# Routed experts on sorted tiles, and the second cross-attention's key side computed for all batches at once

### Which function is being tuned?

```python
# layer 0, experts: 16 experts of 256 -> 128 -> 256, two of them per token
h1 = jnp.einsum('th,ehi->tei', x, w_up)
a = relu2(h1) * combine[:, :, None]          # combine is zero but for the token's two experts
routed = jnp.einsum('tei,eih->th', a, w_down)
shared = relu2(hidden_states @ shared_up) @ shared_down
return routed.reshape(orig_shape) + shared
...
# layer 1, attention: 32 heads of 8; x is layernormed, (x - m) / sqrt(v + eps)
q = x @ Wq.T
k_raw = context @ Wk.T
v_raw = context @ Wv.T
...
q = _rmsnorm(q)                              # t * rsqrt(mean(t * t over the head) + 1e-6)
k = _rmsnorm(k)
scores = jnp.einsum('bhnd,bhmd->bhnm', q, k) * scale
```

### What was edited?

The routed experts no longer run over all tokens. The router's choices are counted by matmuls with triangular and all-one matrices (`rank`); each token's two rows get a slot in a list sorted by expert, in which each expert's part is rounded up to whole tiles of 128 rows, 31 tiles at most. GpSimd scatters the normalised tokens with 16 indirect DMAs into `sorted_x` in DRAM (set to zero before, by ScalarE's DMAs during the first attention). Each tile is loaded, transposed, and goes through its own expert, whose number is read into registers; ScalarE copies the up weights by that number into a fixed buffer. The result goes to `sorted_y`, from which GpSimd gathers each token's two rows with 16 indirect DMAs, and VectorE adds them with their weights. The normalised tokens are kept, all eight batches, in buffers of the first attention.

The second attention's keys of all batches are projected, normalised and split beside the scatters and the tiles, two batches at a time. Its queries are made from x less its mean, without the division by the root of the variance: the query's own norm gets an epsilon scaled by that variance (`eps_v`) instead. The slots of that attention hold only the query side, and their loops are unrolled.

```diff
+TILES = 2 * TOK // P + NE - 1
+TILE_PAIRS = (TILES + 1) // 2
+IN_DEPTH = 6
+OUT_DEPTH = 4
...
+        sorted_x = nc.dram_tensor("sorted_x", (TILES * P, D), F32, kind="Internal").ap()
+        sorted_y = nc.dram_tensor("sorted_y", (TILES * P, D), F32, kind="Internal").ap()
...
+        def tile_x(n):
+            k = n % IN_DEPTH
+            return prob[k // 2][:, (k % 2) * 2 * D:(k % 2 + 1) * 2 * D]
...
-        B_USES = ([("xT", b) for b in range(B_EARLY)] + [("wm",), ("lgT", 0)]
-                  + [("xT", b) for b in range(B_EARLY, NB)] + [("lgT", 1), ("lg",)])
-        BLOCKS = list(range(NE, NCH)) + list(range(NE))
...
-        C_PRO = [("xT", 0), ("cT", 0), ("qk", 0), ("v", 0), ("qkT", 0), ("xT", 1), ("cT", 1), ("qk", 1), ("xT", 2),
-                 ("qkT", 1), ("cT", 2), ("qk", 2)]
-        C_AFTER = 4
+        C_PRO = [("v", 0), ("xT", 0), ("q", 0), ("xT", 1), ("qT", 0), ("q", 1), ("xT", 2), ("qT", 1), ("q", 2)]
         C_STEPS = 4
-        AHEAD = {"v": 1, "o": -1, "xT": 3, "cT": 3, "qk": 3, "qkT": 2}
+        AHEAD = {"v": 1, "o": -1, "xT": 3, "q": 3, "qT": 2}
...
+            def load_pair(n):
+                if n >= IN_DEPTH:
+                    sp.wait_ge(t_full, n - IN_DEPTH + 1)
+                sp.dma_start(used(tile_x(n), n).rearrange("p (t d) -> p t d", d=D), pair_rows(sorted_x, n)
+                             ).then_inc(tile_in[n % IN_DEPTH], 16)
...
+            def store_pair(n):
+                sp.wait_ge(y_out, n + 1)
+                sp.dma_start(pair_rows(sorted_y, n), used(tile_y(n), n).rearrange("p (t d) -> p t d", d=D)
+                             ).then_inc(y_stored[n % OUT_DEPTH], 16)
...
+            sp.wait_ge(scattered, 16 * 2 * NB)
+            for n in range(IN_DEPTH):
+                load_pair(n)
+            for n in range(TILE_PAIRS):
+                if n + IN_DEPTH < TILE_PAIRS:
+                    load_pair(n + IN_DEPTH)
+                store_pair(n)
+                if n in (9, 12):
+                    keys_c_to_dram(n // 12)
...
+                elif use[0] == "rank":
+                    up(0, 3)
+                    down(0, 2)
+                    up(1, 0)
+                    down(0, 3)
+                    up(1, 1)
+                    down(1, 0)
+                    up(1, 2)
+                    down(1, 1)
+                    pe.wait_ge(const_ready, 2)
+                    pe.wait_ge(misc_free, u)
+                    h16 = hot16[:].rearrange("p b e -> p (b e)")
+                    nc.tensor.matmul(bank[:, 0:P], before[:], h16, start=True, stop=False, skip_group_check=True)
+                    for s in range(1, NB):
+                        nc.tensor.matmul(bank[:, s * NE:P], ones16[:], h16[:, 0:P - s * NE], start=False,
+                                         stop=(s == NB - 1), skip_group_check=True)
+                    for b in range(NB):
+                        last = nc.tensor.matmul(bank[:, P:P + NE], ones16[:], hot16[:, b, :], start=(b == 0),
+                                                stop=(b == NB - 1), skip_group_check=True)
+                    last.then_inc(misc_full, 1)
+                    up(1, 3)
+                    down(1, 2)
+                    down(1, 3)
                 elif use[0] == "wm":
...
-            for g in range(2, NCH):
-                if g + 1 < NCH:
-                    up(0, g + 1)
-                else:
-                    up(1, 0)
-                down(0, g)
...
+            def turn(n):
+                pe.wait_ge(tile_in[n % IN_DEPTH], 16 * times_of(n % IN_DEPTH, n + 1, IN_DEPTH))
+                if n >= 2:
+                    pe.wait_ge(t_done, n - 1)
+                for t_ in range(len(tiles_of(n))):
+                    for f in range(2):
+                        last = nc.tensor.transpose(psum[:, 6 + n % 2, (2 * t_ + f) * P:(2 * t_ + f + 1) * P],
+                                                   tile_x(n)[:, (2 * t_ + f) * P:(2 * t_ + f + 1) * P], eye[:])
+                last.then_inc(t_full, 1)
+            def tile_up(n):
+                pe.wait_ge(t_done, n + 1)
+                pe.wait_ge(w_done, n + 1)
+                if n >= 2:
+                    pe.wait_ge(r_done, n - 1)
+                for t_ in range(len(tiles_of(n))):
+                    for f in range(2):
+                        last = nc.tensor.matmul(psum[:, n % 2, t_ * P:(t_ + 1) * P],
+                                                tile_w(n, t_)[:, f * P:(f + 1) * P],
+                                                tile_xT(n)[:, (2 * t_ + f) * P:(2 * t_ + f + 1) * P],
+                                                start=(f == 0), stop=(f == 1))
+                last.then_inc(u_full, 1)
+            def tile_down(n, experts):
+                pe.wait_ge(s_done, n + 1)
+                if n >= 2:
+                    pe.wait_ge(y_out, n - 1)
+                for t_, tile in enumerate(tiles_of(n)):
+                    w = wdn[:, bass.ds(experts[tile], 1), :].rearrange("p o d -> p (o d)")
+                    last = nc.tensor.matmul(psum[:, 2 + n % 2, t_ * D:(t_ + 1) * D],
+                                            act2[n % 2][:, t_ * P:(t_ + 1) * P], w, start=True, stop=True)
+                last.then_inc(d_full, 1)
...
+            experts = owners_on(mybir.EngineType.PE)
+            turn_keys(0)
+            turn_keys(1)
+            pe.wait_ge(k_scaled, CTX_PAIRS)
+            pe.wait_ge(y_free, 2)
+            for n in range(-2, TILE_PAIRS):
+                if n + 2 < TILE_PAIRS:
+                    turn(n + 2)
+                if 0 <= n + 1 < TILE_PAIRS:
+                    tile_up(n + 1)
+                if n >= 0:
+                    tile_down(n, experts)
+                if n in (4, 7):
+                    turn_keys(2 + n // 7)
...
+            def zero_rows(first, n):
+                act.dma_start(sorted_x[first * P:(first + n) * P, :].rearrange("(t p) d -> p t d", p=P),
+                              zero_row[:].unsqueeze(1).broadcast_to((P, n, D))).then_inc(zeros_out, 16)
...
+            def take_weights(n):
+                if n >= 2:
+                    act.wait_ge(u_full, n - 1)
+                for t_, tile in enumerate(tiles_of(n)):
+                    w = wup[:, :, bass.ds(experts[tile], 1), :].rearrange("p f o i -> p f (o i)")
+                    last = nc.scalar.copy(tile_w(n, t_).rearrange("p (f i) -> p f i", f=2), w)
+                last.then_inc(w_done, 1)
...
+            pool.wait_ge(zeros_out, 16 * 4)
+            pool.wait_ge(misc_free, A_END + B_USES.index(("rank",)) + 1)
+            for b in range(NB):
+                for k in range(2):
+                    nc.gpsimd.indirect_dma_start(sorted_x, row_of(k, b), ffn_x(b), None).then_inc(scattered, 16)
+            def gather(b):
+                for k in range(2):
+                    nc.gpsimd.indirect_dma_start(gather_buf(b, k), None, sorted_y, row_of(k, b)
+                                                 ).then_inc(gathered[b], 16)
...
+            def third_c(b):
+                pool.wait_ge(mid_done, NB + b + 1)
+                take_third(nc.gpsimd, b % 2, 0)
+            for r in range(OUT_DEPTH):
+                pool.wait_ge(y_stored[r], 16 * times_of(r, TILE_PAIRS, OUT_DEPTH))
+            for b in range(6):
+                gather(b)
+            third_c(0)
+            for b in (6, 7):
+                gather(b)
+            for b in range(1, NB):
+                third_c(b)
...
+                    ahead, count_ = bank[:, 0:P].rearrange("p (b e) -> p b e", e=NE), bank[:, P:P + NE]
+                    per = [P, 2, NB, NE]
+                    steps.then(nc.vector.tensor_scalar(pages[:, 0, :], count_, float(P - 1), None, ALU.add))
+                    steps.then(nc.vector.tensor_scalar(pages[:, 1, :], pages[:, 0, :], 7, None,
+                                                       ALU.logical_shift_right))
+                    nc.vector.memset(page_end[:, 0:1], 0.0)
+                    steps.then(nc.vector.tensor_tensor_scan(page_end[:, 1:NE + 1], pages[:, 1, :], pages[:, 1, :], 0.0,
+                                                            ALU.add, ALU.max))
+                    steps.then(nc.vector.scalar_tensor_tensor(
+                        out=hot_t[:], in0=page_end[:, 0:NE].unsqueeze(1).broadcast_to((P, NB, NE)), scalar=float(P),
+                        in1=ahead, op0=ALU.mult, op1=ALU.add))
+                    steps.then(nc.vector.tensor_tensor(picked[:], hot_all[:], hot_t[:].unsqueeze(1).broadcast_to(per),
+                                                       ALU.mult))
+                    steps.then(nc.vector.tensor_reduce(slot_f[:].unsqueeze(2),
+                                                       picked[:].rearrange("p k b e -> p (k b) e"), AX_X, ALU.add))
+                    nc.vector.tensor_copy(slots[:], slot_f[:]).then_inc(misc_free, 1)
...
+            def take_turned(n):
+                dve.wait_ge(t_full, n + 1)
```

(199 more changed lines are left out.)

358 lines of the change are left out of this document (219 added, 139 removed).

### Where does the old version spend its time?

One profiled execution on the slowest core, in us unless ns is written; L12 is line 12 of the kernel. 1 busy time (PEld: TensorE's weight loads), 2 busy tenths in 40 slices (PEclk: granted clock), 3 DMA queues, 4 the chain that ended last, 5 costly groups with the idle time before them and its releaser, 6 DMA issues.

```text
span 456.1 us, 7584 instructions
## 1 busy us (share of the span) xinstructions
PE 370.1 (81%) x2754; PEld 221.5 (49%) x2754; DVE 324.0 (71%) x890; ACT 175.4 (38%) x237; POOL 66.2 (15%) x154
## 2 busy tenths in 40 slices
PE   5167887888676679999999999999676797396895
PEld 4023443434333234656666666766444565253453
DVE  7887789898886472864456267677877667869684
ACT  1203655665656412333333423343444344351001
POOL 1323544463422000000000001010000111100000
PEclk9755899999999889999999999999989778886999
DMA  7672486678500300000000000513055525530011
GB/s 243 177 221 72 128 246 218 155 225 245 163 18 13 138 0 1 0 0 2 0 0 1 0 0 3 161 58 105 1 162 162 151 82 153 170 96 0 1 47 46
DMA packets 62371, 41.81 MB, mean 92 GB/s; under 512 B 3968, under 2 KB 60160, under 8 KB 62336
## 3 DMA queue, kind: packets, MB, share of 16 engines
q1 hardware_dynamic: 58240, 34.55, 25.8%
q10 hardware_dynamic: 4096, 6.79, 4.7%
HBM read 26.71 MB, written 14.42 MB: 90 GB/s over the span
## 4 chain that ended last, share of the span: by engine, by line
PE 51%; DVE 32%; issue 6%; POOL 4%; DMA 3%; ACT 2%; SPq 1%; DVEq 0%; POOLq 0%
PE psum L631 14%; PE psum L644 14%; DVE mx L1178 7%; PE psum L719 4%; PE psum L619 3%; PE psum L491 3%; PE psum L542 2%; PE psum L506 2%; DVE rope_ab L1167 2%; PE psum L757 2%; DVE stats L1149 1%; DVE rs_a L1139 1%; DVE rs_a L1138 1%; PE psum L827 1%; PE psum L843 1%
## 5 line engine op out<-in xcount | busy, mean ns | idle before, releaser
L1178 DVE TENSOR_REDUCE mx<-psum 128x2 f32<-128x512 f32 x128 | 81.1, 683 | 14.5 <-PE psum L506 13.1
L1385 DVE SCALAR_TENSOR_TENSOR xall<-psum,comb,xall 128x256 f32<-128x256 f32 x128 | 53.1, 478 | 41.5 <-PE psum L644 41.1
L884 ACT ACTIVATE prob<-psum 128x1024 f32<-128x1024 f32 x64 | 63.9, 1023 | 44.9 <-PE psum L527 44.9
L644 PE MATMUL psum<-wdn,act 128*128 128x256 f32 x320 | 75.5, 379 | 0.7 <-DVE xall L1382 0.7
L631 PE MATMUL psum<-xnT,wup 128*128 128x512 f32 x160 | 75.9, 598 | 0.0
L644 PEld LDWEIGHTS psum<-wdn,act 128*128 128x128 f32 x320 | 60.7, 190 | 25.9 <-issue 19.2
L946 ACT ACTIVATE rel<-psum 128x512 f32<-128x512 f32 x40 | 23.9, 598 | 95.8 <-PE psum L631 95.8
L343 POOL TENSOR_TENSOR parts<-qk_rest,parts 128x512 bf16<-128x512 f32 x15 | 17.4, 1157 | 227.3 <-ACT parts L972 224.0
L506 PE MATMUL psum<-kstk,qstk 64*128 64x256 bf16 x256 | 27.8, 299 | 21.8 <-DVE mx L1178 12.0
L1002 ACT ACTIVATE prob<-psum 128x1024 f32<-128x1024 f32 x32 | 32.6, 1025 | 25.4 <-PE psum L741 25.4
L542 PE MATMUL psum<-prob,vt 128*32 128x256 f32 x512 | 36.7, 399 | 5.8 <-ACT prob L884 4.7
(11 more groups left out here) (156 smaller groups left out, 470.4 us busy)
## 6 DMA issues: line engine op xcount, KB each, us to landing
qstk<-stack_scratch SPq DMA_DIRECT2D x32, 256.0 KB, 4.0
kstk<-stack_scratch SPq DMA_DIRECT2D x30, 256.0 KB, 4.4
stack_scratch<-parts SPq DMA_DIRECT2D x31, 192.0 KB, 2.1
stack_scratch<-parts SPq DMA_DIRECT2D x33, 128.0 KB, 2.1
wup<-in_wup ACTq DMA_DIRECT2D x4, 640.0 KB, 4.6
wdn<-in_wdn ACTq DMA_DIRECT2D x4, 640.0 KB, 5.7
stack_scratch<-parts SPq DMA_DIRECT2D x33, 64.0 KB, 1.9
out<-xall SPq DMA_DIRECT2D x8, 128.0 KB, 1.7
```

The lines of the kernel that those rows point to most:

```text
L644: last = nc.tensor.matmul(y_banks(y)[:, j // 2, (j % 2) * D:(j % 2 + 1) * D], act2[n % 2][:, j * P:(j + 1) * P], wdn[:, BLOCKS[g], :], sta ...
L884: nc.scalar.activation(prob[(b * PAIRS + k) % 3][:], exp_buf(k).rearrange("p a n -> p (a n)"), ACT.Exp, scale=SCALE).then_inc(exp_done, 1)
L1178: nc.vector.tensor_reduce(mx[:, half, :, 4 * s + p4:4 * s + p4 + 1], bank.rearrange("n (b m) -> n b m", b=2), AX_X, ALU.max).then_inc(misc ...
L1385: last = nc.vector.scalar_tensor_tensor(out=xall[:, b, :], in0=src, scalar=comb[:, b, e:e + 1], in1=xall[:, b, :], op0=ALU.mult, op1=ALU.add)
```

### How fast was the old version?

| | before |
|---|---|
| median of 3 runs | 458.61 us (455.12 to 459.67) |
| the profiled execution's own time | 457.93 us |
| its span | 456.1 us |
| mean granted TensorE clock | 0.918 |
| busy PE / DVE / ACT / POOL | 370.1 / 324.0 / 175.4 / 66.2 us |
| DMA | 41.81 MB |

### Faster or slower?

Run time went down by 8.1%.

| | before | after |
|---|---|---|
| median | 457.14 us (4 runs) | 419.92 us (418.32 to 423.48, 4 runs) |
| ratio | | 0.9194, 95% interval 0.9114 to 0.9274 |
| profiled execution, its span | 457.93, 456.1 us | 418.32, 416.6 us |
| busy PE / DVE / ACT / POOL | 370.1 / 324.0 / 175.4 / 66.2 us | 301.3 / 302.5 / 162.3 / 99.5 us |
| mean granted TensorE clock | 0.918 | 0.865 |

The account below looks back on a forecast made before the run. The prediction took TensorE to bound the kernel between router and second attention, and TensorE and waits as much as VectorE to bound that attention's slots. It summed 458.6 - 10 (earlier start) - 8 (slots) = 440 us, range 424 to 461.

Parts of the forecast that it names:

- the price of a tile step: Routed experts: 16 steps of two tiles, 2.6 us of TensorE each, put at 2.9 us, 46 us in all.
- three terms of 0.9: Within a tile step: four transposes, four up matmuls and two down matmuls, 0.9 us of TensorE each, given as 2.6 us.
- the 0.3 us of slack: Tile step: put at 2.9 us, where its matmuls and transposes were counted at 2.6 us.
- the fill time: Tile stage: 5 us to fill and drain, on top of 46 us of steps.
- The transfers to the list: Before the tiles: slots ready near 201 us, 16 scatters at a guessed 1.5 us of GpSimd each, ending near 227 us.
- the return: After tiles end at 280 us: store, gathers, first norm 10 us, first query's chain about 12, writes and reads; attention near 309.
- one query's chain: Ahead of the second attention: the first query's chain, about 12 us, its writes and reads 2.1 and 3.4 us.
- The start of the attention before: Second attention in the kernel before: taken to begin at 319 us, after routed rounds ending about 318 us.
- 10 us forecast for that point: Start of the second attention: near 309 us instead of 319, about 10 us gained from 110 removed.
- 1.5 us a slot: Second attention's five steady slots: key half leaves, expert sums and norms come in; 1.5 us saved each, 8 us counted.
- The routed rounds: Kernel before, after the router: 32 TensorE-bound rounds, 1.72 us up and 1.73 us down, no gaps, 110 us.
- The key side hid beneath the scatters: Before the tiles: key reductions, root steps and scalings, about 14 us on VectorE, hide beneath the 16 scatters.

### Why was the prediction wrong: the direction held, the size was half?

The prediction was 440 us (424 to 461), 18 us faster; the kernel took 419.92 us, 37 us faster.

**The main cause of the outcome: the routed experts on sorted tiles, with the key side computed in the gap that the sorting opens.** With the sorting alone undone the kernel took 458.0 us, against 419.9 with it and 456.8 before: without the tiles nothing is gained. With the key side's work put back into the second attention's slots it took 431.2 us. So the sorted tiles give about 26 us of the 37 even with the slots as long as before, and the key side out of the slots 11 more. (The 26 also hold what else stayed changed in that run: the first batches' key work out of the expert rounds, some 4 us of TensorE, estimated from three context transposes of 0.22 us, half of three projections of 1.73 us and half of two transposes of 0.44 us; and the queries without the root.) The 11 us were gained only together with the sorting: while GpSimd scatters for 20 us, TensorE and VectorE have little else to do, and the key side fits there. With the key side ahead of dense rounds and no scatter to cover it, TensorE spent 9.3 us on it and then stood 7.25 us waiting for the key norms, which took back the 12 us that the slots gained.

**The step that failed first: the price of a tile step.** The prediction put a step of two tiles at 2.6 us of TensorE, took 2.9, and added 5 us to fill and drain: 51 us for the stage. The trace has 2.20 us a step, and 39 us from the first transpose (222.5) to the last down matmul (261.4). 12 us of the miss are here. The largest single error was in the transposes. The row of the earlier trace that was taken as two of them, 0.44 us for four records of 128 x 128, was four. In this kernel a 32-bit matmul leaves two records and a transpose one. The 128-column up matmuls therefore cost 0.89 us for four, the transposes 0.44. Doing each tile's transposes twice, the price that the prediction gave them, made the kernel 7.3 us slower, as 16 times 0.44 says. (The prediction's three terms of 0.9 make 2.7 and not 2.6, which matters little.) The other errors were the 0.3 us of slack and the fill time: with six loads in flight, and VectorE and ScalarE busy for 21.9 and 24.0 us of the 39 beside it, TensorE was busy for 38.35 us of them.

**The transfers to the list were priced too high, the return too low.** The prediction had no row for an indirect DMA and guessed 1.5 us of GpSimd. The trace has 1.26 us from one to the next (0.96 busy, 0.30 between), so 16 scatters take 20 us. With the slots ready 4 us sooner as well, GpSimd was done with them at 218.0 us, 9 us ahead of the forecast 227; but the last landing and the first load took 4.5 us from there, where 2 were forecast. So the tiles began at 222.5 us and not at 229. On the way back the prediction had 29 us from the last tile to the attention, and the trace has 33.3: the last store landed after 2.1 us, the first batch's two gathers were in 6.4 us after the first of them was issued at 264.4 us, and then three batches' queries followed one another 9 us apart (their products at 274.4, 283.7 and 292.7 us), since TensorE has the third batch's product ahead of the first scores. The prediction had counted one query's chain of 12 us with its transfers. These two nearly cancel (6.5 us early, 4.3 us late).

**The start of the attention before was misread by 4 us.** The prediction set it at 319 us, where the last expert's sums begin; the first exponential was at 323.2. Together: 12 + 6.5 - 4.3 + 4 = 18 us, the difference between 10 us forecast for that point and the 27.9 measured.

**The slots gave 13.2 us, not 8.** In the second attention the prediction took TensorE and waits to bound the five steady slots as much as VectorE, and so counted 1.5 us a slot for the key half out and the expert sums in. VectorE's work did fall little: it was busy for 48.1 us of 65 before and 45.0 of 52 after. What the prediction missed are its waits. Before, VectorE waited some 14 us in five slots, 6.3 of them for the square of a four-product projection and 4.4 for the attention's output; after, 3 us. Three findings tie the shorter slots to the key side. Its work put back makes them 63.3 us again. The old kernel with its loops unrolled stays at 456.2 us. And of the work put back, the part of VectorE, ScalarE and GpSimd costs 8.9 us (428.8 us), both parts 11.3 (431.2 us), while the TensorE part alone leaves the time where it was (420.7 us). What they do not show is why the waits went. The slots with the work put back are longer mainly by VectorE's work (53.2 us busy of 64), and not by the waits of before. Nor does VectorE's busy time alone set the slots: 9.1 us more of it made them 9.0 us longer, but with the sorting undone it was 3.4 us less and they took 52.2 us. The 2.4 us by which both parts exceed the second alone are near the spread of the runs and stay unexplained. The queries' norm without the root was not tried alone and may have a share in the waits.

**What held.** The routed rounds were bound by TensorE, 3.45 us each. The key side hid beneath the scatters: TensorE's last wait ahead of the tiles is for the first load and not for the keys. DMA moved 16 MB more and did not bind the tiles: with TensorE 0.44 us a step slower, its share of that stage fell from 0.66 to 0.57.

### What carries over to other kernels?

Price a new loop by counting records of the same form in the trace and dividing by what the code says they are; "x4" may be two matmuls or four transposes, and a factor of two there, times 16 steps, was the largest term of this miss (7 us). An experts stage that serves every token can be replaced by sorted tiles even when two indirect transfers, a store and a load come onto the path, as long as what the dense rounds cost exceeds the tiles and the round trip together. Here it was 130 us from the end of routing (193.7 us) to the next stage's first exponential before, against 102 us after: 4 to count, 25 out, 39 of tiles, 33 back and a last 1 to the exponential, most of the 33 being the next stage's own start. The gap that such a round trip opens is where independent work of a later stage belongs. Moved ahead of the dense rounds, this key side bought nothing.

### What did the runs show of the hardware?

- A GpSimd indirect DMA of 128 rows of 1 KB occupied GpSimd for 0.96 us and one followed another every 1.26 us, the same for scatter and gather; the last scatter landed after 2.4 us. The gathers took 2.7 to 5.1 us to land, the longest being one of the first two, issued while the key stacks' loads were under way:

```profile
264.42 0.98 POOL L1418 DMA_INDIRECT wup<-sorted_y,slots  x1 [11.04 <-DMA sorted_y<-qstk]
265.71 0.96 POOL L1418 DMA_INDIRECT wup<-sorted_y,slots  x1 [0.30 <-issue]
```

- Weights picked by an expert number in a register (the down matmuls) cost no more than fixed ones: four records of 256 columns in 0.87 us, against eight in 1.73 us before.
- From 260 to 270 us, after the tiles, TensorE was busy for 1.8 us, and its granted clock, 1.00 in the tile stage, fell to 0.50, the level of 1.2 GHz; it was still there in the window from 280 to 290 us. Between 262 and 273 us TensorE had nothing to do. The window from 270 to 280 us:

```profile
270.00:280.00 10.00, 3.39 (x8) 1.75 (x8) 7.49 (x26) 0.39 (x1) 7.11 (x8) 0.50 0.38 109
```

Its timeline has four records of one form at either level, the first right behind the tiles, the second the third batch's product:

```profile
260.79 1.03 PE L869 MATMUL psum<-wc,ctx_all 128*128 128x256 f32 x4
292.71 2.05 PE L863 MATMUL psum<-wc,xT 128*128 128x256 f32 x4 [1.97 <-DVE qk_rest L1801]
```

So the lower clock cost about 1.0 us at each of the three batches' products ahead of the first scores. The page "TensorE: Matmul & The Clock Gate" of the Trainium skill, in its part on the clock gate, calls 1.2 GHz the idle state that activity releases; the trace agrees, since the clock was 1.00 in the tile stage ahead of the gap and 0.50 in the sparse stretch behind it, and 1.00 again from 300 to 302 us, when the attention ran.
